# A decoder block on one core: new order in the opening, exponentials behind both evictions, norms and expert outputs dealt out anew in the tail

**Profile.** One profiled execution on the slowest core, in us unless ns is written; L12 is line 12 of the kernel. 1 busy time (PEld: TensorE's weight loads), 2 busy tenths in 40 slices (PEclk: granted clock), 3 DMA queues, 4 the chain that ended last, 5 costly groups with the idle time before them and its releaser, 6 DMA issues.

```text
span 493.8 us, 14159 instructions
## 1 busy us (share of the span) xinstructions
PE 469.6 (95%) x4632; PEld 431.1 (87%) x4632; DVE 380.1 (77%) x1828; ACT 374.0 (76%) x1407; POOL 271.1 (55%) x396
## 2 busy tenths in 40 slices
PE   7778999999999999999999999999999999999993
PEld 7778888989899999999999999999999998798872
DVE  3678778888888877887787777777777777647884
ACT  4547898888877788877778887777777776754866
POOL 5556357876768554555545455444444455534553
PEclk9899999999999999999999999999999999999996
DMA  8750000000000004000000000000000000600003
GB/s 233 239 206 1 1 3 1 2 2 2 1 3 2 2 2 126 2 3 1 3 1 2 2 2 3 1 2 2 2 2 2 1 4 1 171 24 0 9 12 101
DMA packets 15688, 14.58 MB, mean 30 GB/s; under 512 B 2816, under 2 KB 13056, under 8 KB 15488
## 3 DMA queue, kind: packets, MB, share of 16 engines
q1 hardware_dynamic: 14008, 13.19, 8.9%
q10 hardware_dynamic: 1608, 0.49, 0.4%
HBM read 12.23 MB, written 1.44 MB: 28 GB/s over the span
## 4 chain that ended last, share of the span: by engine, by line
PE 68%; DVE 14%; ACT 9%; issue 5%; POOL 1%; DMA 1%; ACTq 0%; SPq 0%; DVEq 0%; POOLq 0%
PE late_bank L570 9%; PE late_bank L618 9%; PE late_bank L587 9%; PE late_bank L602 8%; PE late_bank L72 8%; PE late_bank L73 7%; PE late_bank L74 7%; ACT P L871 5%; DVE P L1172 4%; PE late_bank L305 3%; DVE G L1273 1%; PE late_bank L627 1%; DVE at_PT L1198 1%; PE late_bank L652 1%; DVE at_k L1190 1%
## 5 line engine op out<-in xcount | busy, mean ns | idle before, releaser
L871 ACT ACTIVATE P<-P,at_negmax 128x128 f32<-128x128 f32 x512 | 199.0, 397 | 75.0 <-DVE at_negmax L1172 75.0
L1574 POOL TENSOR_TENSOR P<-P,at_inv 128x512 f32<-128x512 f32 x128 | 136.7, 1079 | 114.4 <-DVE at_inv L1182 114.3
L1198 DVE COPY at_PT<-late_bank 128x512 f32<-128x512 f32 x128 | 87.7, 688 | 35.6 <-PE late_bank L570 35.4
L1172 DVE CUSTOM_DVE_ANT_0 P<-late_bank,maskb 128x128 f32<-128x128 f32 x512 | 110.4, 286 | 2.5 <-PE late_bank L587 2.5
L871 ACT ACTIVATION_READ_ACCUMULATOR P<-P,at_negmax 128x1 f32 x512 | 100.3, 196 | 0.0
L570 PE MATMUL late_bank<-ident,P 128*128 128x128 f32 x512 | 76.3, 273 | 2.5 <-DVE at_negmax L1172 1.8
L570 PEld LDWEIGHTS late_bank<-ident,P 128*128 128x128 f32 x512 | 59.7, 140 | 9.1 <-issue 4.5
L587 PE MATMUL late_bank<-at_k,at_q 64*128 64x128 f32 x1024 | 65.8, 279 | 0.9 <-DVE at_k L1190 0.9
L602 PE MATMUL late_bank<-at_PT,V 128*64 128x128 f32 x1024 | 63.0, 276 | 2.0 <-ACT C L941 2.0
L587 PEld LDWEIGHTS late_bank<-at_k,at_q 64*128 64x128 f32 x1024 | 59.7, 188 | 4.8 <-issue 1.2
L602 PEld LDWEIGHTS late_bank<-at_PT,V 128*64 128x64 f32 x1024 | 55.3, 137 | 5.9 <-issue 2.4
(11 more groups left out here) (213 smaller groups left out, 1068.6 us busy)
## 6 DMA issues: line engine op xcount, KB each, us to landing
ctxT_raw<-in_ctxT SPq DMA_DIRECT2D x1, 1024.0 KB, 8.6
out<-xres SPq DMA_DIRECT2D x4, 224.0 KB, 2.5
x<-in_xT SPq DMA_DIRECT2D x1, 768.0 KB, 11.1
xres<-in_x SPq DMA_DIRECT2D x1, 768.0 KB, 14.7
tap_rows<-in_short_wT SPq DMA_DIRECT2D x3, 192.0 KB, 4.6
sa_wq_raw<-in_sa_wq SPq DMA_DIRECT2D x1, 512.0 KB, 7.9
sa_wk_raw<-in_sa_wk SPq DMA_DIRECT2D x1, 512.0 KB, 9.7
sa_wv_raw<-in_sa_wv SPq DMA_DIRECT2D x1, 512.0 KB, 11.7
```

Source lines behind the costliest of these rows:

```text
L871: last = nc.scalar.activation(P[:, n % 2, h, :], P[:, n % 2, h, :], ACT.Exp, scale=-1.0, bias=negmax[:, n % 2, h:h + 1], accum_out=total[: ...
L1172: last = nc.vector.tensor_tensor_reduce(P[:, n % 2, h, :], score_bank(h), k.maskb[:, cols(n)], scale=1.0, scalar=3.0e38, op0=ALU.add, op1= ...
L1198: nc.vector.tensor_copy(PT[:, HQ * g:HQ * g + HQ, :], banks[T_BANK[g % 2]][:].rearrange("p (h l) -> p h l", h=HQ)).then_inc(pt_ok, 1)
L1574: nc.gpsimd.tensor_tensor(tile, tile, inv[:, n % 2, HQ * g:HQ * g + HQ].unsqueeze(2).to_broadcast([128, HQ, 128]), ALU.mult).then_inc(norm ...
```

**Old kernel.**

- time, median of 3 runs: 496.37 us (495.74 to 497.36)
- time of the profiled execution: 495.88 us
- its span in the profile: 493.8 us
- TensorE matmuls busy: 469.6 us, 95%
- VectorE busy: 380.1 us, 77%
- ScalarE busy: 374.0 us, 76%
- GpSimd busy: 271.1 us, 55%
- chain that ended last: TensorE 68%, VectorE 14%, ScalarE 9%, issue 5%

**Reference program.**

```python
# mixer, per sequence
x = u @ W_in + b_in                      # 128 -> 384
q, k, v = split(causal_conv3(x))
y = q * causal_conv4(k * v)
x = layernorm(x0 + y @ W_out + b_out)
# attention and feed-forward, post-norm, with affine norms
x1 = x
x = layernorm(x + attention(x, x, mask)); x = layernorm(x + attention(x, ctx, mask))
x = layernorm(x + gelu(x @ fc1 + b) @ fc2 + b)
x = layernorm(x1 + x)                    # the outer norm; its result is X4
# last layer
xe, xr = x[:, :16], x[:, 16:]
out_e = gelu(layernorm(xe, g_e, b_e) @ W1_e + b1_e) @ W2_e + b2_e     # one W per token
out_s = gelu(layernorm(xr, g_s, b_s) @ W1_s + b1_s) @ W2_s + b2_s
out = layernorm(x + concat(out_e, out_s))
```

**Patch.** Opening: pair 0's gate goes from GpSimd to VectorE; pair 2's input is loaded and split on its own, earlier; TensorE's, ScalarE's and VectorE's lists are reordered; for pairs 0 to 2 `mixer_output` writes another PSUM bank; the mask is scaled by ScalarE in two halves instead of by VectorE. Pair 0's `mixer_shift` now stands ahead of the split of the second self-attention weight. Loop: the last quarter of exponentials of even items comes behind both copies of projections. Tail: of the last group's four outer norms ScalarE does one and VectorE three; the detour through HBM is per group, with no blank fill; the experts' output norm goes from ScalarE (shift form) to VectorE (subtract, multiply).

```diff
 # SyncE, loads
+            sp.dma_start(xT_raw[:, seqs(2), :], io["xT"][:, seqs(2), :]).then_inc(ld_x[2], 16)
             sp.dma_start(k.xres[:, 0:GRP], tokens[:, 0:GRP]).then_inc(ld_xres[0], 16)
             sp.dma_start(k.raw[SA[1]][:], io[SA[1]]).then_inc(ld_w[SA[1]], 16)
-            sp.dma_start(xT_raw[:, GRP:, :], io["xT"][:, GRP:, :]).then_inc(ld_x[2], 16)
+            sp.dma_start(xT_raw[:, 3 * PAIR:, :], io["xT"][:, 3 * PAIR:, :]).then_inc(ld_x[3], 16)
 # TensorE, opening
             projection(-1, 1, 1)
             projection(-1, 1, 2)
+            projection(-1, 1, 0)
             mixer_output(-1, 0)
-            projection(-1, 1, 0)
-            projection(-1, 2, 1)
+            for c in FIRST_ORDER:
+                projection(-1, 2, c)
             x1_transposes(-1, 0)
-            projection(-1, 2, 2)
-            unit(-2, 0)
-            mixer_output(-1, 1)
-            projection(-1, 2, 0)
-            for j in range(1, 4):
+            for j in range(4):
                 unit(-2, j)
             for j in range(4):
                 unit(-1, j)
+            mixer_output(-1, 1)
             scores(0)
+            projection(-1, 3, 0)
+            projection(-1, 3, 1)
             x1_transposes(-1, 1)
-            for c in range(3):
-                projection(-1, 3, c)
+            projection(-1, 3, 2)
 # ScalarE, opening
+            x_high(2)
             weight_high(SA[0])
             projected(1, 1)
+            mask_bias(0)
             projected(1, 2)
-            x_high(2)
             projected(1, 0)
             weight_high(SA[1])
+            projected(2, 1)
+            projected(2, 2)
             mixer_normal(0)
-            projected(2, 1)
+            projected(2, 0)
             x1_high(0)
-            projected(2, 2)
             weight_high(SA[2])
             q_out(-2, 0)
-            projected(2, 0)
...
             q_out(-1, 0)
+            q_out(-1, 2)
+            mask_bias(1)
+            exps(0, 0)
             mixer_normal(1)
-            q_out(-1, 2)
-            exps(0, 0)
+            projected(3, 0)
             x1_high(1)
-            for c in range(2):
-                projected(3, c)
+            projected(3, 1)
             exps(0, 1)
             projected(3, 2)
 # ScalarE, loop
                 projected(pair_of(p, PROJECT), 0)
-                if p % 2 == 0 and p:
-                    exps(p, 3)
                 projected(pair_of(p, PROJECT), 1)
                 projected(pair_of(p, PROJECT - 1), 2)
-                if p % 2:
+                if p:
                     exps(p, 3)
 # VectorE, opening
+            def first_gate():
+                vec.wait_ge(fix_ok, 2)
+                vec.wait_ge(g_ok, 1)
+                nc.vector.tensor_tensor(yT[:], C[:, 0, 0], G[:], ALU.mult).then_inc(first_y, 1)
...
             inner_convolution(0)
+            first_gate()
+            x_low(2)
             weight_low(SA[0])
             mixer_residual(0)
             mixer_statistics(0)
-            x_low(2)
             mixer_shift(0)
-            inner_convolution(1)
+            weight_low(SA[1])
             x1_low(0)
-            weight_low(SA[1])
+            last_tap(1)
+            tap(1, 0)
+            tap(1, 1)
+            tap(1, 2)
+            k_out(-2, 1)
+            x_low(3)
+            k_out(-2, 3)
+            k_out(-1, 1)
+            k_out(-1, 3)
             mixer_residual(1)
             mixer_statistics(1)
-            k_out(-2, 1)
+            maxima(0, 0)
+            mixer_shift(1)
+            maxima(0, 1)
             weight_low(SA[2])
-            k_out(-2, 3)
-            vec.wait_ge(ld_mask, 16)
-            nc.vector.tensor_scalar(k.maskb[:], k.mask_raw[:], MASKED, None, ALU.mult).then_inc(mask_ok, 1)
-            mixer_shift(1)
-            k_out(-1, 1)
-            x_low(3)
-            k_out(-1, 3)
-            maxima(0, 0)
-            maxima(0, 1)
             x1_low(1)
             inner_convolution(2)
 # ScalarE, tail (outer_normal(3): one sequence instead of four)
             outer_normal(3)
-            act.wait_ge(blank, 16)
-            act.wait_ge(x4_ok, NGRP)
-            for c in (2, 3):
-                park(act, LAST, c)
             z_affine(3)
+            parked_last(act)
+            for i in (2, 3):
+                fetch(act, i, 2 * GRP, NSEQ)
             gelu_experts()
...
-            experts_output()
+            last_half()
             act.wait_ge(ne_ok, 1)
-            for i in (2, 3):
-                store_experts(act, i)
-            last_half()
+            store_experts(act, 3)
 # VectorE, tail
             z_normal_rest()
-            output_sum(1)
+            outer_normal_rest()
             experts_scale(3)
             last_experts_shift()
+            output_sum(1)
...
             output_statistics(3)
+            experts_output()
             last_output()
```

More of the change, by code:

```diff
@@ L321, in mixer_and_attentions @@
         q, kk = k.queries_keys
-        w1e, w2e, zE, hE, hE_in, xE, rE, stats_e, mv_e, rstd_e, minus_e, shift_e = k.expert_tiles
+        w1e, w2e, zE, hE, hE_in, xE, rE, stats_e, mv_e, rstd_e = k.expert_tiles
         PT = k.sb(ctx, "at_PT", [128, H, 128])
@@ L354, in mixer_and_attentions @@
         ld_taps, ld_x, ld_xres = (k.sems(ctx, "mx", names) for names in
[L355 removed]
+                                  ("ld_tap0 ld_tap1 ld_tap2", "ld_x0 ld_x1 ld_x2 ld_x3", "ld_xres0 ld_xres1"))
         ld_w = dict(zip(WEIGHTS + ("ctxT",), k.sems(ctx, "mx", " ".join("ld_" + n for n in WEIGHTS + ("ctxT",)))))
         ZT_BANK, W1_BANK, W2_BANK, E1_BANK, E2_BANK = 5, 7, (6, 2, 3, 0), 1, FC2_BANK
[L358 removed]
+        (ld_w1e, ld_w2e, r3_ok, x4a, zT_mm, z_ok, ze_scaled, ze_ok, w1_mm, gs_ok, w2_mm, out_res, xe_in,
          e1_mm, e1_b, e1_g, e2_mm, re_ok, link, mv_e_ok, rstd_e_ok, ne_ok, stored, zeroed) = k.sems(
[L360 removed]
+             ctx, "ff", """ld_w1e ld_w2e r3_ok x4a zT_mm z_ok ze_scaled ze_ok w1_mm gs_ok w2_mm out_res xe_in
              e1_mm e1_b e1_g e2_mm re_ok link mv_e_ok rstd_e_ok ne_ok stored zeroed""")
@@ L364, in mixer_and_attentions @@
         shift_inner, shift_outer, shift_out = k.sems(ctx, "ff", "shift_inner shift_outer shift_out")
-        gained_ok, x4_ok, z_normal_ok, z_half_ok, out_ok, last_ok, last_half_ok, blank = k.sems(
-            ctx, "ff", "gained_ok x4_ok z_normal_ok z_half_ok out_ok last_ok last_half_ok blank")
-        moved, ze_last, shift_e_ok, minus_e_ok = k.sems(ctx, "ff", "moved ze_last shift_e_ok minus_e_ok")
+        gained_ok, x4_ok, z_normal_ok, z_half_ok, out_ok, last_ok, last_half_ok, x4_half_ok = k.sems(
+            ctx, "ff", "gained_ok x4_ok z_normal_ok z_half_ok out_ok last_ok last_half_ok x4_half_ok")
+        moved, ze_last = k.sems(ctx, "ff", "moved ze_last")
+        parked = k.sems(ctx, "ff", "parked0 parked1 parked2 parked3")
+        first_y = k.sems(ctx, "mx", "first_y")[0]
         plain_hi, plain_lo, tapped_ok, blank_taps = k.sems(ctx, "mx", "plain_hi plain_lo tapped_ok blank_taps")
@@ L375, in mixer_and_attentions @@
         LAST_MEANS = 4 * NGRP
+        OUT_MEANS = 6 * NGRP + 2
+        HALF = LAST * GRP + 1
         def quarter(bank):
@@ L443, in mixer_and_attentions, with out1_bank @@
         TAPPED = 5
+        def out1_bank(m):
+            return W_BANK if m < FIRST_PAIRS else OUT1_BANK
         def c_bank(m, c):
@@ L467, in store_experts, with park, fetch, parked_last @@
                              rE[QUADRANT * i:QUADRANT * i + NSEQ]).then_inc(stored, 16)
-        def park(engine, g, c):
-            engine.dma_start(io["scratch"][:, group(g), c], X4[c * EQ:(c + 1) * EQ, group(g), :]).then_inc(parked, 16)
+        def park(engine, part, signal):
+            engine.dma_start(io["scratch"][:, part], X4[0:NEXP, part, :]).then_inc(signal, 16)
+        def fetch(engine, i, first, end):
+            engine.dma_start(xE[QUADRANT * i + first:QUADRANT * i + end],
+                             io["scratch"].rearrange("(c i) s d -> i s c d", i=EQ)[i, first:end]).then_inc(xe_in, 16)
+        def parked_last(engine):
+            for signal in parked[2:]:
+                engine.wait_ge(signal, 16)
         @block.sync
@@ L503, in _ @@
             sp.wait_ge(zeroed, 2)
-            sp.dma_start(io["scratch"].rearrange("i s c d -> (i s) c d"), xE[:]).then_inc(blank, 16)
-            sp.wait_ge(blank, 16)
-            for g in range(NGRP):
+            for g in range(2):
                 sp.wait_ge(x4_ok, g + 1)
[L508 to L511, removed]
+                park(sp, group(g), parked[g])
+            for g in range(2):
+                sp.wait_ge(parked[g], 16)
+            for i in range(EQ):
+                fetch(sp, i, 0, 2 * GRP)
+            sp.wait_ge(x4_ok, LAST)
+            park(sp, group(2), parked[2])
+            sp.wait_ge(x4_ok, NGRP)
+            sp.wait_ge(x4_half_ok, 1)
+            park(sp, group(LAST), parked[LAST])
+            parked_last(sp)
+            for i in (0, 1):
+                fetch(sp, i, 2 * GRP, NSEQ)
```

(93 more changed lines are left out.)

7 lines of the change are left out of this document (1 added, 6 removed).

**Effect.** Change in run time: -0.3%.

| | before | after |
|---|---|---|
| time, median of 22 runs each | 496.44 us (494.95 to 499.34) | 495.0 us (493.37 to 497.16) |
| time of the profiled execution | 495.88 us | 495.38 us |
| its span | 493.8 us | 493.1 us |
| TensorE matmuls busy | 469.6 us, 95% | 471.0 us, 96% |
| VectorE busy | 380.1 us, 77% | 381.8 us, 77% |

The ratio is 0.997, with a 95% interval of 0.9956 to 0.9984: about 1.5 us less, between 0.8 and 2.2. The direction was forecast and the time lies in the forecast range, but the step was to be 3.6 us.

What follows compares the result with a forecast made beforehand. The prediction took TensorE to bound the kernel, with gains only at the two ends. Opening 3.5 and tail 0.2 off 496.4 gave 492.7, stated as 492.8 us, range 490.3 to 495.8.

Steps and rivals of the forecast that it cites:

- Fill TensorE's hole of 2.19 us: about 2 us: Opening, after pair 1's second projection: pair 1's third projection and gating on VectorE remove about 2 us of TensorE idle time.
- the way to the other side: Pair 0's normalisation comes later, TensorE idles there, its clock drops later, outer norms delay experts: about 497.9 us; slower 0.07.
- The scores start 3 to 5 us earlier, since VectorE's list is relieved: Opening: 3.7 us taken from before VectorE's key copies, less about 1 us moved in, starts scores 3 to 5 us earlier.
- Only part stays; I keep 3.5 us from the whole opening: Whole opening: gain of 3.5 us kept, as split and moments still come soon after, when ScalarE and VectorE pace first exponentials.
- A slow stretch of TensorE may shrink by 1 us or move: Opening, after the hole: TensorE's slow projections shrink by about 1 us or merely move, as it waits for pair 0's normalisation.
- The loop: 0: Body: the exponentials' new place matters for even items alone and has an item's slack, so 0.
- The tail: -0.2: Tail: ScalarE's earlier last half gives back about 0.5 us, VectorE's outer norms cost TensorE about 0.3; net -0.2, within noise.
- Both priced terms: Tail: about 0.5 us back from ScalarE's last half, about 0.3 us TensorE cost from outer norms ahead of last expert scaling.

**Why the direction was right and the size was not.**

**The main cause.** The change made the kernel about 1.5 us faster (496.44 to 495.0) because its new opening lets the first attention start about 2.9 us earlier. Of that 0.9 us is lost again before the second item's maxima, and the new tail costs about 0.7 us more on average. With the new opening alone the kernel took 494.65 us (ratio 0.9963, 0.9943 to 0.9984), with the new tail alone 497.62 us (ratio 1.0029, 1.001 to 1.0049), against 496.84 before on the same chip. An item is the attention of one sequence, numbered from 0 to 31, and its maxima are VectorE's row maxima of its scores. A pair is two sequences in the mixer ahead of the attention.

The sum closes. Nine traces with the new opening have item 0's first maxima at 30.8 to 32.3 us, 31.4 on average, against 34.3 in both traces with the old one: -2.9. The distance to item 1's maxima is 15.1 to 15.2 us in eight of them and 15.0 in one, against 14.3: +0.9. The rest of the loop is the same to 0.1 us. From item 31's maxima to the end, the three traces with the old tail took 74.5, 74.5 and 75.0 us, the six with the new one 76.1, 76.0, 76.1, 74.7, 74.7 and 74.6, on average 0.7 more. Together -1.3 us, and -1.44 was measured between the medians.

**"Fill TensorE's hole of 2.19 us: about 2 us."** The hole was filled, but nothing of it shows at the step that gates the attention's first products, pair 0's low part on VectorE. It started at 21.72 and 21.27 us in the two traces with the old opening and at 20.98 to 22.58 in the nine with the new one, at 21.5 on average in both. The chain of waits after runs through the other engines there (start us, us, what):

```profile
16.85 0.74 POOL KV L1692
...
18.12 0.73 POOL rstd L1737
...
18.88 0.70 DVE shift L1339
...
20.00 0.49 ACT N L981
...
20.54 0.45 PE late_bank L705 x2
...
21.01 0.40 ACT x1T_hi L994
...
21.43 0.44 DVE x1T_lo L1346
```

TensorE did pair 2's projection early and then stood waiting for this chain; the prediction named that as the way to the other side and should have charged it here. The work taken ahead no longer stands between the low part and the first scores, and may have a share in what was gained there; no run separates the two.

**"The scores start 3 to 5 us earlier, since VectorE's list is relieved."** Right at its lower end: 3.2 us in the pair of traces, 2.9 on average, and on average all of it behind pair 0's low part. Before, VectorE worked without a pause from 24.94 to 31.4 us, and the key copies stood behind the mask scaling, the third split and pair 1's residual. After, VectorE waits for TensorE ahead of three of its four key copies (0.52, 1.07 and 1.07 us), so it no longer sets the pace there. This is read from the traces; no run took these pieces away one by one.

**"Only part stays; I keep 3.5 us from the whole opening."** This is the term that failed most. The opening kept 2.0. The residual of pair 1, at 24.94 before, came at 29.53, and everything behind it moved with it: from item 0's first maxima, pair 1's low part came after 4.34 us instead of 2.92, and item 1's maxima 10.85 us behind it instead of 11.36. What exactly gives 0.9 us back is not settled. It is not VectorE's work ahead of that low part: with the third weight's split moved to GpSimd, VectorE waited 2.49 us instead of 1.35 and the distance between the maxima of items 0 and 1 stayed at 15.18 us. It is not pair 1's chain alone: with that chain put ahead, its low part came 1.4 us earlier and the distance was still 15.14, as TensorE now waited 1.29 us for ScalarE's copies. From the low part on, the chain of waits after runs over VectorE alone from 35.8 to 44.8 us (taps, maxima, key copies), and no run made that shorter. That ScalarE's list as a whole is what holds the stretch is an idea that no run tested either.

**"A slow stretch of TensorE may shrink by 1 us or move."** It was gone between 10 and 20 us in the changed kernel's first trace, at a clock of 1.00 against 0.86, but the runs do not show that the change did this. The other trace with the old opening has a clock of 1.00 there too, and its scores start at 32.97 us, as with the slow stretch (32.98): it had cost the scores nothing. The window and the scores of that other trace:

```profile
10.00:20.00 10.00, 7.02 (x55) 6.47 (x54) 5.79 (x16) 5.13 (x10) 5.31 (x9) 1.00 0.81 278
```

```profile
32.97 2.06 PE L604 MATMUL late_bank<-at_k,at_q 64*128 64x128 f32 x32 [0.88 <-DVE at_k L1198]
```

Two of the nine traces with the new opening have such a stretch between 20 and 30 us (clock 0.83), and there it costs. From pair 0's low part to the scores they took 9.5 us, where the seven others took 8.3. So the new opening made TensorE the engine that sets the pace in front of the first scores, and a fall of its clock there now counts.

**"The loop: 0."** Right: 370.7 us from item 1's to item 31's first maxima in both kernels.

**"The tail: -0.2."** Wrong in sign, by about 0.9 us on average. Both priced terms were there. TensorE waited 0.28 us longer for the three outer norms on VectorE, and ScalarE's last half, no longer behind expert stores, began 0.10 us after VectorE's instead of 0.50. What was left out is what goes with the longer wait. In all six traces with the new tail TensorE's clock fell from 2.4 to 1.2 GHz inside the experts' first products, which took 3.72 to 4.54 us; in the five others (three with the old tail, two with the norms back on ScalarE) it fell behind them, and they took 3.64 each time. This alone cost little. In three of the six the clock then came back after 3.4 us, as in the five others, and the stretch from item 31's maxima to the end took 74.6 to 74.7 us, as with the old tail. In the other three, where it had fallen earliest (2.7 to 3.2 us after the start of these products, 3.3 to 4.6 in all others), it stayed at 1.2 GHz for 6.8 us, through most of TensorE's last products, and the stretch took 76.0 to 76.1. These three traces are the whole 0.7 us of the average.

With the four outer norms on ScalarE again and the rest of the new tail kept, the stretch was 74.3 and 74.0 us, with 3.4 us at half clock. So the traces point at dealing the norms out three to one as what makes the tail slower, with the rest of the new tail gaining a little. It is not proven: these are two traces, and the time of that kernel, 494.87 us, does not stand out from those of the kernels with the norms on VectorE (494.73 to 495.24). What makes the half-clock stretch 6.8 us long in one execution and 3.4 in another stays open. In the changed kernel TensorE had waited 0.45 us for the last transposes before the fall and a little before the experts' products, and in the window from 475 to 480 us it was busy for all 5.00 us at a clock of 0.77. The Trainium skill ("TensorE: Matmul & The Clock Gate", section "HAM oscillation") describes the falling clock for a kernel that stands waiting for DMA over and over; here the trace shows it after waits of under half a microsecond for other engines, and the measurement decides.

**What to carry to other kernels.**

When an idle stretch of the busiest engine is filled with work that is needed later, follow the chain that gates the next stage: if it runs through other engines, the stage's start may not move (2.2 us filled, the gating step at 21.5 us on average with either opening). Relieving the list in front of the first big stage pays (2.9 us), but what was postponed comes back inside that stage; price it before keeping the gain, and take one wait away at a time to see whether another takes over. Near the end of a kernel, a wait of 0.3 us on TensorE can come with more half clock: here with 1.5 us more in three of six traces and with nothing in the others.

**What the runs showed of the hardware.**

**The spread of the times goes with TensorE's clock.** In 35 executions of the kernel before, on one chip, the mean granted clock lay between 0.977 and 0.996. The ten at 0.996 had spans of 492.8 us on average, the six at 0.984 of 496.1. That is more than twice the effect that was to be measured, so a single pair of runs could have shown either sign. What held still were distances between the same two instructions, such as the 370.7 us of the loop.

**VectorE's multiply slowed beside GpSimd's scaling of the exponentials.** After the change the last tap of pair 1, at 21.77 us with GpSimd idle, took 0.40 us, and that of pair 2, at 35.78, took 0.42. The same instruction for pair 3, while GpSimd scaled item 0's exponentials (from 40.28, 2.27 us for two), took 1.12:

```profile
35.78 0.42 DVE L1290 TENSOR_SCALAR G<-KV,inner,inner_b 128x256 f32<-128x256 f32 x1
...
40.53 1.12 DVE L1290 TENSOR_SCALAR G<-KV,inner,inner_b 128x256 f32<-128x256 f32 x1
```

Not all of GpSimd's work slows it: the multiply at 35.78 overlapped a GpSimd addition (35.32 to 36.05). The Trainium skill ("Trainium Architecture — The Big Picture", section "What this means for kernel authors") says that VectorE and GpSimd share a port pair under an exclusive lock; the slow row agrees with it, the row at 35.78 does not show it, and no run here took GpSimd's work away to prove it.
